# Six blocks on one core: value products of the 64-wide attention one pair later, first scores ahead of the last turns, top-2 gates applied at the end

**Profile.** How to read it: one execution, slowest core, us unless ns; L and a number is a source line. 1 busy time by engine, 2 the same in 40 slices (tenths; PEclk the granted TensorE clock), 3 DMA queues, 4 the chain that set the end, 5 groups by cost and what they waited for, 6 DMA issues and landing times. The chain is left out here.

```text
span 1527.9 us, 21571 instructions
## 1 busy us (share of the span) xinstructions
PE 1155.6 (76%) x6074; PEld 751.5 (49%) x6074; DVE 859.2 (56%) x2069; ACT 604.6 (40%) x1448; POOL 559.2 (37%) x567
## 2 busy tenths in 40 slices
PE   3999379999996699464691768888888888464691
PEld 3777334444444677343571534444444444253571
DVE  6344667777773444468346545545545554468444
ACT  0133136666663043120132336646655466220132
POOL 3377421111101367454375022323223222254374
PEclk9999669999998599776695879999999999776596
DMA  4012200000003111430123112212222222040122
GB/s 165 25 53 51 69 18 17 15 21 14 17 10 120 34 44 53 110 163 4 50 52 98 34 43 68 67 50 63 64 53 62 56 64 54 23 172 4 47 53 68
DMA packets 74528, 85.87 MB, mean 56 GB/s; under 512 B 12112, under 2 KB 54864, under 8 KB 74192
## 3 DMA queue, kind: packets, MB, share of 16 engines
q1 hardware_dynamic: 66512, 68.60, 15.0%
q0 software_dynamic: 7936, 16.27, 4.1%
HBM read 42.09 MB, written 13.37 MB: 36 GB/s over the span
## 5 line engine op out<-in xcount | busy, mean ns | idle before, releaser
L1445 ACT ACTIVATE a_main_probs<-ps,a_main_neg_top 128x512 f32<-128x512 f32 (+3 forms) x256 | 131.9, 528 | 138.7 <-DVE a_main_neg_top L1498 138.7
L1025 DVE TENSOR_REDUCE a_tops<-ps 128x2 fp32r<-128x1024 f32 x128 | 153.4, 1221 | 44.1 <-PE ps L868 42.2
L986 ACT ACTIVATE a_probs<-ps 128x512 f32<-128x512 f32 x256 | 139.0, 595 | 52.0 <-PE ps L876 47.7
L1498 DVE CUSTOM_DVE_ANT_0 ps<-ps,a_main_mask_row 128x512 f32<-128x512 f32 (+3 forms) x256 | 118.9, 515 | 36.7 <-PE ps L1343 36.7
L1359 PE MATMUL ps<-ident,a_main_probs 128*128 128x128 f32 x640 | 97.1, 283 | 54.4 <-ACT a_main_turned L1456 54.3
L1456 ACT ACTIVATE a_main_turned<-ps 128x384 f32<-128x384 f32 (+1 forms) x192 | 94.8, 534 | 52.1 <-PE ps L1359 52.0
L1359 PEld LDWEIGHTS ps<-ident,a_main_probs 128*128 128x128 f32 x640 | 70.5, 141 | 84.7 <-ACT a_main_turned L1456 80.2
L1343 PE MATMUL ps<-a_main_k,a_main_q 64*128 64x128 f32 (+3 forms) x512 | 98.5, 484 | 15.4 <-POOL a_main_q L1292 15.4
L1518 DVE TENSOR_TENSOR a_main_o_t<-ps,a_main_rec_wide 128x512 f32<-128x512 f32 x32 | 22.1, 692 | 149.8 <-PE ps L1380 149.8
L876 PE MATMUL ps<-a_q_all,a_k_one 128*128 128x512 f32 x256 | 102.1, 457 | 3.3 <-ACT a_probs L986 2.2
L868 PE MATMUL ps<-a_k_one,a_q_all 128*128 128x512 f32 x256 | 96.3, 460 | 6.7 <-DMA a_k_one<-a_k_all 3.5
(11 more groups left out here) (376 smaller groups left out, 2723.9 us busy)
## 6 DMA issues: line engine op xcount, KB each, us to landing
a_main_swapped<-a_main_part SPq DMA_DIRECT2D x256, 64.0 KB, 2.0
r_w<-in_L_W SPq DMA_DIRECT2D x16, 512.0 KB, 8.2
a_main_v_now<-a_v_all SPq DMA_DIRECT2D x32, 256.0 KB, 2.7
r_bias<-in_L_b SPq DMA_DIRECT2D x2, 2560.0 KB, 16.2
f0a_w<-in_L_W SPq DMA_DIRECT2D x8, 512.0 KB, 6.8
a_k_one<-a_k_all SPq DMA_DIRECT2D x64, 64.0 KB, 2.0
f0b_w<-in_L_W SPq DMA_DIRECT2D x8, 512.0 KB, 6.9
f0a_exp_back<-f0a_back SPq DMA_DIRECT2D x8, 256.0 KB, 4.8
```

The source lines that it names most:

```text
L986: act.activation(probs[:, gi % 2, kc, hh, :], PSC[kc % 2], ACT.Exp, scale=HD8 ** -0.5).then_inc(exped, 1)
L1025: dve.tensor_reduce(tops[:, k % 2, 2 * half:2 * half + 2, ROWS * hh], PTOP[half], AX.X, ALU.max, negate=True).then_inc(top_read, 1)
L1445: last = act.activation(probs[:, k % 2, hh, row:row + keys], PS[bank][:, hh, at:at + keys], ACT.Exp, scale=-1.0, bias=neg_top[:, k % 2, qc ...
L1498: last = dve.tensor_tensor_reduce(out=s, in0=s, in1=mask_row[:, BANK - keys:], scale=-1.0, scalar=HIGHEST, op0=ALU.add, op1=ALU.min, accum ...
```

**Starting point.**

| what | before |
|---|---|
| time, median of 3 | 1530.53 us (1529.4 to 1532.86) |
| the profiled execution's own time | 1529.69 us |
| its span in the trace | 1527.9 us |
| granted TensorE clock, mean | 0.872 |
| TensorE matmul busy | 1155.6 us (76%) |
| VectorE busy | 859.2 us (56%) |
| ScalarE busy | 604.6 us (40%) |
| GpSimd busy | 559.2 us (37%) |
| DMA packets, MB | 74528, 85.87 |

**Computes.**

```python
x = x + 0.5 * L0_ffn(layernorm(x))    # 8 experts, top 2, silu, 128 -> 512 -> 128
x = x + L0_attn(layernorm(x))         # 16 heads of 8
x = x + 0.5 * L0_ffn(layernorm(x))
x = x + 0.5 * L1_ffn(layernorm(x))    # row attention, then 8 experts, top 1, relu
x = x + L1_attn(layernorm(x))         # below
x = x + 0.5 * L1_ffn(layernorm(x))

def L0_ffn(x):                        # x: 2048 rows x 128, float32
    gate = top2_softmax_weights(x @ Wr.T)
    y = silu(x @ W1[e].T) @ W2[e].T   # for the two experts of each row
    return sum over the two experts of gate * y

def L1_attn(x):                       # batch 4, 512 tokens, width 128, 16 heads of 64
    q, k, v = split(x @ W_qkv)
    q, k = rope(q), rope(k)           # t * cos + rotate_half(t) * sin
    attn = softmax(causal(q @ k.T * 64 ** -0.5))
    return layernorm(relu((attn @ v) @ W_o1) @ W_o2) * gamma
```

**Change tried.** In the attention, k and q are projected two pairs ahead, into four buffers each that hold the cosine part until GpSimd adds the swapped sine part. The first scores of the next pair are issued between the previous pair's turns, the value products run for the pair before the previous one, and the copies of the second head's turned weights wait for those products. In the top-2 stages the expert results are scattered unweighted; the gates stay in row order and multiply the rows in the final addition, in eight operations of 128 columns for each group instead of two of 512.

```diff
-        if top2:
-            pe.wait_ge(gate_placed, 1)
-            for v in range(V):
-                last = pe.matmul(GATES, in_lane[:, v, :].bitcast(F32), in_gate[:, v, :], start=(v == 0),
-                                 stop=(v == V - 1))
-            last.then_inc(gates_turned, 1)
...
-        def place_gates():
-            weigh()
-            dve.tensor_tensor(in_gate[:], tile_on[:], gates[:].unsqueeze(2).to_broadcast([P, V, J]),
-                              ALU.mult).then_inc(gate_placed, 1)
...
-                dve.tensor_scalar(y[:, j % YS, :], PY[j % 2], gate_sb[:, j:j + 1], None, ALU.mult).then_inc(y_ready, 1)
+                dve.tensor_copy(y[:, j % YS, :], PY[j % 2]).then_inc(y_ready, 1)
...
         if top2:
-            place_gates()
+            weigh()
...
-        if top2:
-            dve.wait_ge(gates_turned, 1)
-            link(dve.tensor_copy(gate_sb[:], GATES))
...
         for g in range(GROUPS):
             dve.wait_ge(back_loaded[g], 16 * K)
             a = acc[:, GROUP * g:GROUP * (g + 1), :]
+            if not top2:
+                dve.tensor_tensor(a, a, back[:, GROUP * g:GROUP * (g + 1), :], ALU.add)
+                continue
             for k in range(K):
-                t = slice(TILES * k + GROUP * g, TILES * k + GROUP * (g + 1))
-                link(dve.tensor_tensor(a, a, back[:, t, :], ALU.add))
+                for t in range(GROUP * g, GROUP * (g + 1)):
+                    v = TILES * k + t
+                    last = dve.scalar_tensor_tensor(out=acc[:, t, :], in0=back[:, v, :], scalar=gates[:, v:v + 1],
+                                                    in1=acc[:, t, :], op0=ALU.mult, op1=ALU.add)
+                link(last)
...
-    part, swapped = st.sb("part", [P, 4, BANK]), st.sb("swapped", [P, 2, BANK])
-    q = st.sb("q", [P, 2, BANK])
-    kk = st.sb("k", [P, 2, BANK])
+    part, swapped = st.sb("part", [P, 2, BANK]), st.sb("swapped", [P, 2, BANK])
+    q = st.sb("q", [P, 4, BANK])
+    kk = st.sb("k", [P, 4, BANK])
...
-    rec_cols, rec_wide = st.sb("rec_cols", [P, GROUP * 2, HD64]), st.sb("rec_wide", [P, BANK])
+    rec_cols, rec_wide = st.sb("rec_cols", [P, GROUP * 2, HD64]), st.sb("rec_wide", [P, 2, BANK])
...
-    turned, hid = st.sb("turned", [P, 2, CAUSAL]), st.sb("hid", [P, BANK])
+    turned, hid = st.sb("turned", [P, 3, CAUSAL]), o_t[:, PAIRS - 1, :]
...
+    MIXED = PAIRS + 2
+
     def ring_project(b, k, w):
 
-        if k < 0:
-            return w, w
-        if k == 0:
-            return 2 + w, w
-        at = 3 * k + 1 + (2 * w if k == PAIRS + 1 else w)
+        if k < 2:
+            return 2 * (k + 2) + w, w
+        at = 3 * k + 2 + (2 * w if k == MIXED else w)
         return ITEMS * b + at, at % 2
 
-    def ring_sums(b, k, last=False):
-
-        at = 3 * k + 1 + (0 if last else 4 if k == PAIRS + 1 else 2)
+    def ring_sums(b, k, last=0):
+
+        at = 3 * (LAST - 1) + 2 + last - 1 if last else 3 * k + 2 + (4 if k == MIXED else 2)
         return ITEMS * b + at, at % 2
 
     def ring_mix(b, which):
 
-        at = 3 * (PAIRS + 1) + 1 + (1, 3)[which]
+        at = 3 * MIXED + 2 + (1, 3)[which]
         return ITEMS * b + at, at % 2
 
-    END = ITEMS * (B - 1) + 3 * LAST + 1
+    END = ring_sums(B - 1, LAST, 2)[0]
+
+    def turned_at(k, hh):
+
+        return 2 if hh else k % 2
...
                 sp.wait_ge(taken, ring_project(b, k, w)[0] + 1)
                 for to in range(4):
                     sp.dma_start(swapped[HALF * to:HALF * (to + 1), w, :],
-                                 part[HALF * (to ^ 1):HALF * ((to ^ 1) + 1), 2 * w + 1, :]).then_inc(half_moved[w], 16)
-
+                                 part[HALF * (to ^ 1):HALF * ((to ^ 1) + 1), w, :]).then_inc(half_moved[w], 16)
+
+        def pair(b, k, last=0):
+            if not last:
+                swap(b, k)
+            if k >= 2:
+                sp.wait_ge(filled, ring_sums(b, k, last)[0] + 1)
+                load(b, k)
+
...
 
-            p = PAIRS * b + k + 1
-            par = (k + 1) % 2
-            if k >= 1:
-                pool.wait_ge(s_ready, 3 * (p - 1))
+            p = PAIRS * b + k + 2
+            if k >= 2:
+                pool.wait_ge(s_ready, 3 * (p - 3))
             for which, to in enumerate((kk, q)):
                 pool.wait_ge(taken, ring_project(b, k, which)[0] + 1)
                 pool.wait_ge(half_moved[which], 64 * (p + 1))
-                pool.tensor_tensor(to[:, par, :], part[:, 2 * which, :], swapped[:, which, :],
+                pool.tensor_tensor(to[:, (k + 2) % 4, :], to[:, (k + 2) % 4, :], swapped[:, which, :],
                                    ALU.add).then_inc(rotated, 1)
...
         def project(b, k, w):
 
-            row, j = place(b, k + 1)
+            row, j = place(b, k + 2)
             at, bank = ring_project(b, k, w)
-            if k >= 0:
+            if k >= -1:
                 pe.wait_ge(taken, at - 1)
...
 
-        def turn(p, k, hh):
-
-            if hh == 0:
+        def turn(p, k, hh, fills=(0, 1, 2)):
+
+            if (hh, fills[0]) == (0, 0):
                 pe.wait_ge(exped, 2 + 3 * (p + 1))
-            for fill, chunks in enumerate(TURN_BANKS):
+            for fill in fills:
                 n = 3 * hh + fill
                 pe.wait_ge(t_copied, 7 * p + n + 1)
-                for kc in chunks:
+                for kc in TURN_BANKS[fill]:
...
-                    last = pe.matmul(RING[bank][r, kc * P:], v_now[:, k % 2, kc, r], turned[:, hh, first:first + n],
+                    last = pe.matmul(RING[bank][r, kc * P:], v_now[:, k % 2, kc, r], turned[:, turned_at(k, hh), first:first + n],
...
-        def pair(b, k, last=False):
+        def pair(b, k, last=0):
             p = PAIRS * b + k
-            scores(p, k, 0)
             if not last:
                 project(b, k, 0)
             scores(p, k, 1)
-            if k == PAIRS + 1:
+            if k == MIXED:
                 mix(*ring_mix(b, 0))
+            if k:
+                turn(p - 1, k - 1, 0, (0, 1))
             if not last:
                 project(b, k, 1)
             if k:
-                turn(p - 1, k - 1, 0)
+                turn(p - 1, k - 1, 0, (2,))
             scores(p, k, 2)
-            if k:
-                turn(p - 1, k - 1, 1)
-                spread_rec(p - 1, k - 1)
-            if k == PAIRS + 1:
+            if k == MIXED:
                 at, bank = ring_mix(b, 1)
                 mix2(at, bank, at - 1)
             if k:
-                sums(p - 1, k - 1, *ring_sums(b, k, last))
-
-        for w in range(2):
-            project(0, -1, w)
-        for k in range(2):
+                turn(p - 1, k - 1, 1, (0, 1))
+            if k >= 2:
+                sums(p - 2, k - 2, *ring_sums(b, k, last))
+            if last < 2:
+                scores(p + 1, k + 1, 0)
+            if k:
+                turn(p - 1, k - 1, 1, (2,))
+                spread_rec(p - 1, k - 1)
+
+        for k in range(-2, 0):
+            for w in range(2):
+                project(0, k, w)
+        scores(0, 0, 0)
+        for k in range(3):
             pair(0, k)
         with pe.Fori(0, B - 1) as b:
-            for k in range(2, PAIRS + 2):
+            for k in range(3, PAIRS + 3):
                 pair(b, k)
-        for k in range(2, PAIRS):
-            pair(B - 1, k, last=(k == LAST))
-        for hh in range(2):
-            turn(NP - 1, LAST, hh)
+        for k in range(3, PAIRS):
+            pair(B - 1, k, last=max(0, k - LAST + 2))
+        turn(NP - 1, LAST, 0)
+        sums(NP - 2, LAST - 1, END + 1, (END + 1) % 2)
+        turn(NP - 1, LAST, 1)
         spread_rec(NP - 1, LAST)
-        sums(NP - 1, LAST, END + 1, (END + 1) % 2)
-        mix(END + 2, (END + 2) % 2)
-        mix2(END + 3, (END + 3) % 2, END + 3)
+        sums(NP - 1, LAST, END + 2, (END + 2) % 2)
+        mix(END + 3, (END + 3) % 2)
+        mix2(END + 4, (END + 4) % 2, END + 4)
...
-            act.activation(rec_wide[:], PT[(7 * k + 6) % 2], ACT.Copy).then_inc(t_copied, 1)
-
-        def pair(b, k):
+            act.activation(rec_wide[:, k % 2, :], PT[(7 * k + 6) % 2], ACT.Copy).then_inc(t_copied, 1)
+
+        def pair(b, k, last=0):
             p = PAIRS * b + k
             exps(p, k, 0)
             if k:
                 copy_turned(p - 1, k - 1, 0)
             exps(p, k, 1)
+            if k >= 2:
+                act.wait_ge(filled, ring_sums(b, k, last)[0] + 1)
             if k:
                 copy_turned(p - 1, k - 1, 1)
                 copy_rec(p - 1, k - 1)
...
-            if k >= 0:
-                dve.wait_ge(rotated, 2 * (PAIRS * b + k) + w + 1)
-            dve.tensor_tensor(part[:, 2 * w, :], RING[bank], tab[:, 0, :], ALU.mult)
-            dve.tensor_tensor(part[:, 2 * w + 1, :], RING[bank], tab[:, 1, :], ALU.mult).then_inc(taken, 1)
-
-        def take_out(p, j, at, bank):
+            if k >= -1:
+                dve.wait_ge(rotated, 2 * (PAIRS * b + k + 1) + w + 1)
```

(116 more changed lines are left out.)

**Forecast.** TensorE was taken to set the pace in the 64-wide attention and the top-2 stages; 24 us saved in the attention plus 20 us from the gates made 44 us, so 1487 us, range 1471 to 1506.

**After the run.** The changed kernel takes 1457.62 us (median of 4, 1455.54 to 1458.09), the kernel before 1529.97 us in the same comparison (1527.79 to 1532.86). The profiled execution has a span of 1456.1 us against 1527.9.

A forecast was written before the change was run, and what follows sets the result against it.

The forecast's parts named there:

- Gates: forecast 20 us: Both top-2 expert stages: unweighted scatter with late gates was to save net 10 us a stage, 20 us in all.
- 11.5 us earlier: Top-2 stages: without the gate products, the first turn of rows was to come near 49 us, not 60.46.
- took off 1.5 us for the later multiplication: End of each top-2 stage: gates applied behind the loads were to cost 1.5 us.
- both places: The 64-wide attention and the two top-2 expert stages; in each, TensorE was taken to set the pace.
- the estimated 2.1: Final addition of the top-2 stages: a group's 1.42 us was to become eight narrow operations of 2.1 us.
- 10 were forecast: Each top-2 stage: net 10 us shorter, from an earlier start of about 11.5 us and a 1.5 us cost.
- 10.2 us is the floor: 64-wide attention: TensorE is busy 10.20 of a pair's 12.17 us, none of it removed, so 10.2 us bounds a pair.
- the 1.1 us of wait that it foresaw: 64-wide attention: about 1.1 us of idle a pair stays, as second scores wait for third exponentials behind the value products.
- the 0.85 of its sum: 64-wide attention: 0.85 us less a pair, at 11.3 us, times 31 intervals, giving 26 us.
- the attention's forecast: 64-wide attention: 24 us saved, from 26 us over 31 intervals less 2 us for the longer start and end.
- 2.2 us of gaps a pair: 64-wide attention before the change: TensorE's waits ahead of turns (45.7 us) and projections (16.7 us), over about 29 pairs.
- forecast 2 us slower: Start and end of the 64-wide attention: both together were to be longer by 2 us.

**Why the forecast had the direction and missed the size.**

The main cause of the measured 72 us is the order of TensorE's work in the 64-wide attention, made possible by the longer lead of the projections: a pair of heads takes 10.51 us instead of 12.17, and the 32 pairs 392.2 us instead of 447.2. With the gates put back as they were and the attention changed, the kernel takes 1477.24 us: 53 of the 72 us are the attention's and 20 the gates'. With the new gates and the longer lead kept, but value products and first scores both behind the last turns as before the change, it takes 1494.5 us: the order is worth 36.9 us.

**Gates: forecast 20 us, measured 19.6, with two errors that nearly cancel.** The forecast let the first tile start at 49 us instead of 60.46 once the 13.88 us of gate products were gone, 11.5 us earlier, and took off 1.5 us for the later multiplication. The second tile of rows is turned at 48.90 us. From the first tile's result on, GpSimd issues a scatter and a gather every 2.57 us without a pause until the gathers are through, while TensorE needs 2.30 us a tile, so it is GpSimd's chain that sets the pace behind the start, and not TensorE, as the forecast had it for both places. That chain starts and ends 12 us earlier (first and last scatter of the first stage, before, then after):

```profile
68.97 1.01 POOL L493 DMA_INDIRECT f0a_back<-f0a_exp_y,f0a_exp_scatter_i  x1 [12.67 <-DVE f0a_exp_y L717]
...
157.32 0.97 POOL L493 DMA_INDIRECT f0a_back<-f0a_exp_y,f0a_exp_scatter_i  x1 [0.30 <-issue]
```

```profile
57.02 1.01 POOL L491 DMA_INDIRECT f0a_back<-f0a_exp_y,f0a_exp_scatter_i  x1 [1.06 <-DVE f0a_exp_y L704]
...
145.19 0.97 POOL L491 DMA_INDIRECT f0a_back<-f0a_exp_y,f0a_exp_scatter_i  x1 [0.30 <-issue]
```

From the last scatter to the end of the stage it is 14.2 us before and 16.5 after: the late gates cost 2.3 us there and 1.9 in the second stage (14.4 and 16.3), not 1.5. A group's addition takes 2.3 us, not the estimated 2.1. In the second stage the last scatter comes 11.7 us sooner after the stage's start. Each stage came out 9.8 us shorter, where 10 were forecast.

**Lead of two pairs: not in the sum, and needed.** In the kernel before, the rotation of q ended just ahead of the first scores that read it (1077.46 us against 1077.72), so the waits of the attention show almost nothing there (0.2 us, once). In the new order the first scores come earlier. Made to wait for the rotation that a lead of one pair would give, they stall 2.7 us a pair, and the kernel takes 1578.7 us (measured once), longer than before the change.

**Order: the step that failed is "10.2 us is the floor".** The forecast took TensorE's busy time of 10.20 us in a pair for its work, added the 1.1 us of wait that it foresaw, and got 11.3 us; a pair takes 10.51. (12.17 less 11.3 is 0.87 and not the 0.85 of its sum, which is worth 0.6 us.) The wait was right in place and nearly in size: 0.90 us, of the second scores for the third exponentials. The floor was not: the changed kernel does the same 64 recorded matmuls in 9.61 us busy, and three other orders show 9.80, 10.06 and 10.07 us.

The profile models where a matmul ends. Where the next one follows at once, that end lies behind the next one's start and adds nothing; ahead of a wait it counts in full, and the first part of the wait is booked as busy. The starts show it. In the kernel before, seven turns (transposes of 128x128 blocks, done as matmuls) run into the pair's first wait and count 0.93 us, and the four turns of the reciprocals run into its third and count 0.65 (PEld is the weight load, PE the matmul, and the bracket the idle time ahead):

```profile
1069.39 0.93 PE L1359 MATMUL ps<-ident,a_main_probs 128*128 128x128 f32 x7
1070.67 0.31 PEld L1359 LDWEIGHTS ps<-ident,a_main_probs 128*128 128x128 f32 x3 [0.60 <-ACT a_main_turned L1456]
1070.68 0.55 PE L1359 MATMUL ps<-ident,a_main_probs 128*128 128x128 f32 x3 [0.36 <-ACT a_main_turned L1456]
...
1074.12 0.55 PE L1359 MATMUL ps<-ident,a_main_probs 128*128 128x128 f32 x3 [1.35 <-ACT a_main_turned L1456]
1074.50 0.65 PE L1367 MATMUL ps<-ident,a_main_rec_cols 128*128 128x128 f32 x4
1075.42 2.37 PE L1380 MATMUL ps<-a_main_turned,a_main_v_now 128*64 128x512 f32 x16 [0.26 <-ACT a_main_turned L1456]
```

In the changed kernel a projection follows both groups at once, 0.74 and 0.35 us behind their starts:

```profile
1020.31 0.60 PE L1365 MATMUL ps<-ident,a_main_rec_cols 128*128 128x128 f32 x4
1020.66 0.48 PE L1327 MATMUL ps<-a_main_xh,a_main_wh 128*128 x1
...
1023.57 0.98 PE L1357 MATMUL ps<-ident,a_main_probs 128*128 128x128 f32 x7
1024.31 0.48 PE L1327 MATMUL ps<-a_main_xh,a_main_wh 128*128 x1
```

These two places are 0.19 and 0.30 of the 0.59 us; small differences make up the rest. A short wait can vanish altogether: with the first scores issued behind the last turns, TensorE turns the next fill 0.46 us behind the start of the last projection matmul, where it is 0.24 in the changed kernel, and no idle time is shown:

```profile
1019.40 0.40 PE L1329 MATMUL ps<-a_main_xh,a_main_wl 128*128 x1
...
1019.86 0.55 PE L1357 MATMUL ps<-ident,a_main_probs 128*128 128x128 f32 x3
```

The Trainium skill's page "Perfetto Trace Analysis" says, in "Identifying the Most-Contended Engine", that matmul busy time is no good measure of how close one is to the limit, because matmuls are pipelined. By that rule 10.20 us was no floor, and this case's traces agree, with 9.61 to 10.20 us for the same work. Over the 29 intervals from the third pair's first scores to the last's, 0.79 us a pair (11.3 less 10.51) is 23 us, three quarters of the 31 us that the attention's forecast was short.

**The gaps: one of the two was none.** The forecast also counted 2.2 us of gaps a pair, 45.7 us ahead of turns and 16.7 us ahead of projections over 29 pairs. The pair's idle time is 1.97 us, the waits of 0.36, 1.35 and 0.26 us above, all for ScalarE's copies. The 16.7 us are idle time of weight loads, which run ahead of the matmuls:

```profile
1066.61 0.19 PEld L1329 LDWEIGHTS ps<-a_main_xh,a_main_wh 128*128 128x128 f32 x1 [0.76 <-DVE a_main_o_t L1518]
```

```profile
1016.16 0.19 PEld L1327 LDWEIGHTS ps<-a_main_xh,a_main_wh 128*128 128x128 f32 x1 [0.76 <-issue]
```

The first row is of the kernel before, the second of the kernel with first scores behind the last turns, where nothing is waited for at that place. Both have 0.76 us, and in both the projection's matmul starts 1.06 us behind the first scores. The sum of the forecast went by 10.2 and 1.1 us and did not use these gaps.

**Start and end: forecast 2 us slower, measured 7.3 us faster.** In the kernel before, the first two pairs waited for their rotations, 8.57 and 6.70 us; now only the first does:

```profile
882.51 2.08 PE L1343 MATMUL ps<-a_main_k,a_main_q 64*128 64x512 f32 x4 [8.57 <-POOL a_main_q L1292]
896.47 2.08 PE L1343 MATMUL ps<-a_main_k,a_main_q 64*128 64x512 f32 x4 [6.70 <-POOL a_main_q L1292]
```

```profile
865.77 2.08 PE L1341 MATMUL ps<-a_main_k,a_main_q 64*128 64x512 f32 x4 [5.66 <-POOL a_main_q L1289]
```

From the first projection to the third pair's first scores it was 38.7 us and is 28.9 (before 872.3 to 910.98, after 855.6 to 884.47). The end, from the last pair's first scores, is 2.5 us longer: 33.8 against 31.3.

**What each part of the order is worth.** All with the gates changed and the long lead. With value products and first scores both behind the last turns the kernel takes 1494.5 us. With only the products between the turns it takes 1471.3, with only the first scores there 1464.2, with both 1457.6. So either one closes most of the gap (23 or 30 us) and the second adds 14 or 7 us. The comparison is not quite clean: the kernels of 1494.5 and 1464.2 us also have a second buffer for the second head's turned weights, so that ScalarE's copies do not wait for the products, and load one block of W_o1 in place of eight. The rest, from the 1510 us that the kernel before would take with the new gates (1529.4 less 19.6) to 1494.5, falls to the lead, the finer split of the turns and the later pair of the products together; they were not taken apart.

**My second theory fell.** I held that the 0.90 us left would vanish if the value products stood behind the turns, and expected about 1433 us. It took 1464.2: the first scores then wait 0.85 us for the second exponentials. The scores have two PSUM buffers, so each step of scores waits for the exponentials two steps back, and the products had covered that wait. In every order that was tried with the long lead TensorE shows 0.8 to 1.4 us of idle time a pair, nearly all of it for a result of ScalarE.

Two differences lie in code that the change does not touch: 0.9 us more in the attention with heads of 8, and 2.0 us more between the second top-2 stage and the first projection of the 64-wide attention. They go with the clock: the mean granted clock is 0.92 there instead of 0.93, and 0.72 instead of 0.73, and TensorE's busy time 0.9 and 2.4 us longer for the same number of matmuls. With the gates put back the first stretch took 306.7 us, so it varies from one execution to the next. Why was not tested.

**What to carry to other kernels.**

Don't take matmul busy time in a stretch with stalls as the floor of a reordering: compare, from start to start, the same group of matmuls where a wait follows and where none does (0.93 against 0.74 us here), and expect busy time to fall as stalls close. Idle time of the weight loads alone is no loss: 0.76 us of it stood in front of matmuls that were not late. When work is moved to fill a wait, write down for each piece the wait that it covers where it stands now; a piece moved to fill one gap uncovers another. And before work is moved earlier, look at how much slack its inputs have: it was 0.26 us here, and more had to be bought with two more buffers each for k and q.

**What the runs showed of the hardware that was not expected.**

A pause on TensorE can cost more than its length. With the first scores held back for the rotations, TensorE paused 2.7 us in a pair and the granted clock stood at 0.62 in the 4.2 us behind it, a mixture of its two levels of 1.2 and 2.4 GHz, then at 1.00. In the kernel before, behind a pause of 6.70 us, it stood at 0.51, the lower level, for 5.6 us:

```profile
896.40:902.00 5.60, 5.53 (x15) 2.52 (x15) 2.70 (x7) 1.45 (x4) 1.06 (x2) 0.51 0.01 3
902.00:910.00 8.00, 6.27 (x41) 3.98 (x41) 3.65 (x14) 5.97 (x19) 2.19 (x2) 1.00 0.27 66
```

In the kernel before, pauses of up to 1.35 us in every pair left it at 1.00 over the whole 12.17 us of a pair. The Trainium skill's page "TensorE: Matmul & The Clock Gate", in "What's actually happening", says that the low state is the default and that activity releases it; the traces agree, with 0.51 behind the long pause and 1.00 later. With the first scores held back, the low clock makes pairs of 14.0 us out of the 13.2 us that the wait alone would give (10.51 and 2.7).
